# A selective scan read out by tokens: TensorE transpositions that add in PSUM, and more of the scan's inputs made by ScalarE

## The diff under test

The sum over the states is now kept by tokens: `accumulate` is four transpositions of 128x128 blocks that add in PSUM, and the skip term and z are made by tokens too. The gated product is turned back by four transpositions (`turn_g`) and a ScalarE copy (`take_g`) ahead of the output projection. In the second half nine steps instead of three have no VectorE product, and there ScalarE multiplies the turned u by B (`scale_u`, two instructions of 128x256 from PSUM), which TensorE transposes into the bank. The first output projection stands at step 3 instead of 2, its sum into the residual at step 4 instead of 3; behind the scan, the second stands behind two units of the experts. Two GpSimd pieces move by a step.

```diff
-    BY_PE = (8, 10, 12, 13, 14, 15, NS + 3, NS + 5, NS + 7)
+    BY_PE = (8, 10, 12, 13, 14, 15, NS + 3, NS + 5, NS + 7, NS + 9, NS + 11, NS + 12, NS + 13, NS + 14, NS + 15)
...
+        scaled_u = [tile[:].rearrange("p k t -> p (k t)").rearrange("p (t d) -> p t d", t=TB) for tile in (sp_in, hT)]
+        by_token = yps[:].rearrange("p k t -> p (k t)").rearrange("p (t d) -> p t d", t=TB)
+        gated = g[:].rearrange("p k t -> p (k t)").rearrange("p (t d) -> p t d", t=TB)
+        gT = hn[:].rearrange("p t d -> p (t d)").rearrange("p (k t) -> p k t", k=KD)
...
             for n in range(NS - 1):
                 read_out(1, n)
-                if n == 3:
+                if n == 2:
+                    split.low(pool, 1)
+                if n == 4:
                     ffn.scales(pool, 0)
-                    split.low(pool, 1)
...
+            def z_by_token(h, t):
...
+                for k in range(KD):
+                    mm = nc.tensor.matmul(bank_of(h, Z)[:, t * D:(t + 1) * D], hT_of[h][:, k, t * P:(t + 1) * P],
+                                          w_in[:, 1, k, :], start=(k == 0), stop=(k == KD - 1))
...
                 for t in range(TB):
                     for k in range(KD):
...
+                        else:
+                            mm = nc.tensor.transpose(bank[:, k, t * P:(t + 1) * P], scaled_u[at % 2][:, t, k * P:(k + 1) * P],
+                                                     ident[:])
                 mm.then_inc(s_B, 1)
 
             def accumulate(step):
...
-                nc.tensor.matmul(yps[:].rearrange("p k t -> p (k t)"), ident[:],
-                                 hc[:, step % NHC].rearrange("p k t -> p (k t)"), start=(n == 0),
-                                 stop=(n == NS - 1)).then_inc(s_hcu, 1)
+                for t in range(TB):
+                    for k in range(KD):
+                        mm = nc.tensor.matmul(by_token[:, t, k * P:(k + 1) * P], hc[:, step % NHC, k, t * P:(t + 1) * P],
+                                              ident[:], is_transpose=True, start=(n == 0 and t == 0 and k == 0),
+                                              stop=(n == NS - 1), skip_group_check=True)
+                mm.then_inc(s_hcu, 1)
...
+            def turn_g(h):
+
+                pe.wait_ge(s_g, h + 1)
                 for k in range(KD):
...
+                    for t in range(TB):
+                        mm = nc.tensor.transpose(bank_of(h, GT)[:, k * TH + t * P:k * TH + (t + 1) * P],
+                                                 gated[:, t, k * P:(k + 1) * P], ident[:])
+                mm.then_inc(s_full, 1)
 
             def out_proj(h):
-                pe.wait_ge(s_g, h + 1)
+                pe.wait_ge(s_hT, 2 * KD + h + 1)
...
+            def fill():
+                keep_busy(nc, front[1][:, 0:P], ident, 3)
+
+            ffn_pieces = {1: lambda: turn_g(0), 3: lambda: out_proj(0), 4: lambda: (accumulate_skip(1), fill()), 6: lambda: fill(),
...
             accumulate(2 * NS - 1)
+            experts(1, 1)
+            turn_g(1)
+            experts(1, 2)
             out_proj(1)
-            experts(1, 1)
-            experts(1, 2)
             experts(1, 3)
...
+            def scale_u(step):
+
+                n, at = step - NS, BY_PE.index(step)
+                act.wait_ge(s_full, full(1, UT))
+                act.wait_ge(s_inj, operand(B_TURNED, 1))
+                act.wait_ge(s_B, BY_PE[at - 2] + 1)
+                for t in range(TB):
+                    ins = nc.scalar.activation(scaled_u[at % 2][:, t, :], bank_of(1, UT)[:, t * D:(t + 1) * D], ACT.Copy,
+                                               scale=b_turned[:, 1, t, n:n + 1])
+                ins.then_inc(s_inj, 1)
...
+            pieces = {0: lambda: split.high(act, 1), 1: lambda: scale_u(NS + 5), 2: lambda: (take_g(0), split.high(act, 2), ssd.rates(act)),
+                      3: lambda: scale_u(NS + 7), 4: lambda: split.high(act, 3),
+                      5: lambda: (ffn.take_zT(act, 0, 2), scale_u(NS + 9)), 6: lambda: split.high_ssd(act, 0),
+                      7: lambda: (scale_u(NS + 11), split.high_ssd(act, 1)), 8: lambda: scale_u(NS + 12),
+                      9: lambda: scale_u(NS + 13), 10: lambda: scale_u(NS + 14),
+                      11: lambda: (scale_u(NS + 15), tables.load(tables.SILU), ffn.silu(act, 0, 0), ffn.silu(act, 0, 1)),
...
+            take_g(1)
             ffn.silu(act, 1, 1)
...
-                if n == 3:
+                if n == 4:
                     add_output(0)
                     ffn.statistics(dve, 0)
```

More of the change, by code:

```diff
@@ L703, in phase_mamba_ffn @@
     NCQ = 4
-    HT, XC, CV, Z, DBC, DT, BT, UT = range(8)
+    HT, XC, CV, Z, DBC, DT, BT, UT, GT = range(9)
     WARM_UP = 12
-    BY_PE = (8, 10, 12, 13, 14, 15, NS + 3, NS + 5, NS + 7)
+    BY_PE = (8, 10, 12, 13, 14, 15, NS + 3, NS + 5, NS + 7, NS + 9, NS + 11, NS + 12, NS + 13, NS + 14, NS + 15)
     with ExitStack() as ctx:
@@ L784, in phase_mamba_ffn @@
         s_full = sem("front_full")
-        s_hT = sem("hT_ready")
+        s_hT = sem("hT_then_turned_g_ready")
         s_xc = [sem(f"xc{h}_ready") for h in range(2)]
@@ L823, in phase_mamba_ffn @@
         bias.whole = g[0:bias.E + 2]
-        u_turned = (g[:].rearrange("p k t -> p (k t)"), y2[:].rearrange("p k t -> p (k t)"))
+        u_turned = g[:].rearrange("p k t -> p (k t)")
         b_diag = hT[:].rearrange("p i (k t) -> p i k t", k=TB)
+        scaled_u = [tile[:].rearrange("p k t -> p (k t)").rearrange("p (t d) -> p t d", t=TB) for tile in (sp_in, hT)]
+        by_token = yps[:].rearrange("p k t -> p (k t)").rearrange("p (t d) -> p t d", t=TB)
+        gated = g[:].rearrange("p k t -> p (k t)").rearrange("p (t d) -> p t d", t=TB)
+        gT = hn[:].rearrange("p t d -> p (t d)").rearrange("p (k t) -> p k t", k=KD)
         def dve_injects(step):
@@ L834, in phase_mamba_ffn @@
         operands = [(B_TURNED, 0), (U_TURNED, 0), (DIAGONAL, 8), (DIAGONAL, 10), (DIAGONAL, 12), (DIAGONAL, 13), (DIAGONAL, 14),
-                    (B_TURNED, 1), (DIAGONAL, 15), (U_TURNED, 1)] + [(DIAGONAL, step) for step in BY_PE if step >= NS]
+                    (B_TURNED, 1), (DIAGONAL, 15)] + [(DIAGONAL, step) for step in BY_PE if step >= NS]
         def operand(kind, of):
@@ L840, in phase_mamba_ffn @@
         front_banks = ({HT: front[0][:], XC: front[1][:], CV: front[0][:], Z: spare[:],
-                        DBC: front[0][:], DT: front[1][:], BT: front[0][:], UT: front[0][:]},
+                        DBC: front[0][:], DT: front[1][:], BT: front[0][:], UT: front[0][:], GT: front[1][:]},
                        {HT: Bps[:, 1].rearrange("p i t -> p (i t)"), XC: mix_bank[:],
                         CV: turn_bank[:], Z: front[1][:], DBC: front[0][:], DT: front[1][:],
-                        BT: spare[:], UT: spare[:]})
+                        BT: spare[:], UT: spare[:], GT: mix_bank[:]})
         halves = {(0, HT, 1): Bps[:, 0, 0], (0, XC, 1): yps[:, 0], (0, CV, 1): mix_bank[:, 0:TH]}
         order = [(0, HT, 0), (0, HT, 1), (0, XC, 0), (0, XC, 1), (0, CV, 0), (0, CV, 1), (1, HT), (0, DBC), (0, DT), (0, BT), (0, Z),
-                 (1, XC), (0, UT), (1, CV), (1, Z), (1, DBC), (1, BT), (1, DT), (1, UT)]
+                 (1, XC), (0, UT), (1, CV), (1, Z), (1, DBC), (1, BT), (1, DT), (1, UT), (0, GT), (1, GT)]
         def bank_of(h, use):
@@ L969, in _ @@
                 read_out(1, n)
-                if n == 3:
+                if n == 2:
+                    split.low(pool, 1)
+                if n == 4:
                     ffn.scales(pool, 0)
-                    split.low(pool, 1)
                 if n == 5:
                     split.low(pool, 2)
-                if n == 7:
+                if n == 6:
                     split.low(pool, 3)
@@ L1004, in transposes, with in_proj @@
                             mm.then_inc(s_full, 1)
-            def in_proj(h, use, m, ks=range(KD)):
-                if use == Z and h == 1:
-                    pe.wait_ge(s_delta, KD)
[L1011 to L1018, removed]
+            def in_proj(h, m):
+                if h == 0:
+                    pe.wait_ge(s_wi, 16)
+                for k in range(KD):
+                    pe.wait_ge(s_hT, KD * h + k + 1)
+                    mm = nc.tensor.matmul(half_of(h, XC, m), w_in[:, 0, k, m * P:(m + 1) * P], hT_of[h][:, k, :],
+                                          start=(k == 0), stop=(k == KD - 1))
+                if h == 0 or m == KD - 1:
+                    mm.then_inc(s_full, 1)
+            def z_by_token(h, t):
+                if h == 1:
+                    pe.wait_ge(s_delta, KD)
+                pe.wait_ge(s_hT, KD * (h + 1))
+                pe.wait_ge(s_wz, 16)
+                for k in range(KD):
+                    mm = nc.tensor.matmul(bank_of(h, Z)[:, t * D:(t + 1) * D], hT_of[h][:, k, t * P:(t + 1) * P],
+                                          w_in[:, 1, k, :], start=(k == 0), stop=(k == KD - 1))
+                if t == TB - 1:
```

(76 more changed lines are left out.)

## What the kernel has to compute

```python
xz = h @ in_proj_w.T
xc, z = jnp.split(xz, 2, axis=-1)
xc = _silu(causal_conv4(xc, conv_w) + conv_b)
dBC = xc @ x_proj_w.T                      # delta (64), Bm (16), Cm (16)
delta = _softplus(delta @ dt_proj_w.T + dt_proj_b)
deltaA = jnp.exp(delta[..., None] * A)     # 16 states per channel
BX = (delta * xc)[..., None] * Bm[:, :, None, :]
hs = scan over tokens of h = deltaA * h + BX
y = jnp.einsum('blhn,bln->blh', hs, Cm) + D * xc
out = y * _silu(z) @ out_proj_w.T
return x + out
```

## Where the time went without the edit

| | before |
|---|---|
| time, median of 3 | 215.34 us (215.28 to 215.83) |
| profiled execution | 216.65 us, span 214.9 us on the slowest core |
| spans of the 8 cores | 211.9 to 214.9 us |
| granted TensorE clock, mean of each core | 0.992 to 0.999 |
| busy in the span: TensorE matmul | 191.0 us, 89% |
| VectorE | 163.0 us, 76% |
| ScalarE | 120.5 us, 56% |
| GpSimd | 102.1 us, 48% |

### One profiled run, no edit

How to read it: one execution, slowest core, us unless ns; L and a number is a source line. 1 busy time by engine, 2 the same in 40 slices (tenths; PEclk the granted TensorE clock), 3 DMA queues, 4 the chain that set the end, 5 groups by cost and what they waited for, 6 DMA issues and landing times. The chain is left out here.

```text
span 214.9 us, 3764 instructions; the slowest of 8 cores (211.9 to 214.9 us)
## 1 busy us (share of the span) xinstructions
PE 191.0 (89%) x1279; PEld 131.9 (61%) x1279; DVE 163.0 (76%) x397; ACT 120.5 (56%) x243; POOL 102.1 (48%) x141
## 2 busy tenths in 40 slices
PE   6897899999989789796989988989988997997982
PEld 6785677666646433342566557548878996864641
DVE  2255998688899999998898877899998394277452
ACT  2377799999599995620234544678512351225240
POOL 7244468776976898455295522130894002012101
PEclk9999999999999999999999999999999998899999
DMA  7896696540331303000000000000111111000000
GB/s 100 258 287 230 92 313 161 161 114 6 98 82 25 88 3 98 2 0 0 0 0 3 2 0 5 0 0 0 21 19 18 21 19 15 0 3 2 0 24 24
DMA packets 14525, 12.32 MB, mean 57 GB/s; under 512 B 10406, under 2 KB 11818, under 8 KB 14506
## 3 DMA queue, kind: packets, MB, share of 16 engines
q1 hardware_dynamic: 14506, 12.08, 22.1%
HBM read 11.25 MB, written 0.29 MB: 54 GB/s over the span
## 5 line engine op out<-in xcount | busy, mean ns | idle before, releaser
L935 POOL TENSOR_TENSOR shared_region<-shared_region,m_c_sb 128x512 f32<-128x512 f32 x31 | 39.4, 1274 | 13.7 <-DVE shared_region L1483 8.9
L1113 PE MATMUL m_yps<-shared_region,ident 128*128 128x512 f32 x64 | 32.8, 597 | 1.0 <-DVE shared_region L1502 0.6
L1304 ACT ACTIVATE shared_region<-m_delta,m_a_neg 128x256 f32<-128x256 f32 x64 | 27.9, 497 | 3.6 <-DVE shared_region L1483 2.3
L532 ACT ACTIVATE f_s<-m_front,scale_back 128x512 f32<-128x512 f32 x12 | 8.1, 686 | 18.6 <-PE m_front L483 18.6
L664 DVE SCALAR_TENSOR_TENSOR f_acc<-f_s,f_gate,f_acc 128x256 f32<-128x256 f32 x30 | 14.8, 493 | 2.5 <-ACT f_s L532 1.5
L1483 DVE TENSOR_TENSOR_SCAN shared_region<-shared_region,m_carry,m_Bps 128x256 f32<-128x256 f32 x22 | 15.4, 735 | 0.8
L1113 PEld LDWEIGHTS m_yps<-shared_region,ident 128*128 128x128 f32 x64 | 11.3, 191 | 6.8 <-POOL shared_region L935 2.6
L1483 DVE TENSOR_TENSOR_SCAN shared_region<-shared_region,m_Bps 128x256 f32<-128x256 f32 x22 | 13.7, 670 | 0.8 <-issue 0.3
L480 PE MATMUL m_front<-f_parts,f_zh 128*128 128x512 f16 x48 | 14.3, 378 | 0.0
L1973 POOL TENSOR_TENSOR s_rr<-s_ms,shared_region 128x1 f32<-128x1 f32 x2 | 1.1, 538 | 26.3 <-DVE s_ms L2639 26.3
L431 POOL TENSOR_TENSOR f_rr<-f_ss,f_half 128x1 f32<-128x1 f32 x6 | 3.6, 597 | 18.7 <-ACT f_sq L550 18.7
(11 more groups left out here) (426 smaller groups left out, 516.5 us busy)
## 6 DMA issues: line engine op xcount, KB each, us to landing
m_c_sb<-m_c_rows SPq DMA_DIRECT2D x8, 512.0 KB, 5.0
split_whole<-in_L_ffn_expert_w SPq DMA_DIRECT2D x4, 512.0 KB, 9.8
s_w_in<-in_L_attn_b_W_in SPq DMA_DIRECT2D x2, 656.0 KB, 10.2
m_w_conv<-in_L_attn_a_conv_w SPq DMA_DIRECT2D x2, 512.0 KB, 7.4
x_res<-in_L_attn_a_x SPq DMA_DIRECT2D x2, 256.0 KB, 6.0
m_w_in<-in_L_attn_a_in_proj_w SPq DMA_DIRECT2D x2, 256.0 KB, 8.7
s_w_out<-in_L_attn_b_W_out SPq DMA_DIRECT2D x1, 512.0 KB, 10.4
m_w_out<-in_L_attn_a_out_proj_w SPq DMA_DIRECT2D x1, 256.0 KB, 9.9
```

Of the source, the lines that this page charges most:

```text
L532: nc.scalar.activation(self.s[:, q, EB * j:EB * (j + 1), :].rearrange("p e n -> p (e n)"), self.h_bank(unit), ACT.Silu, scale=self.scale.b ...
L935: nc.gpsimd.tensor_tensor(hc[:, step % NHC], hs[:, step % NHS], bc_mid(c_sb[:, quad % 2, n % NCQ, :], KD), ALU.mult).then_inc(s_hc, 1)
L1113: nc.tensor.matmul(yps[:].rearrange("p k t -> p (k t)"), ident[:], hc[:, step % NHC].rearrange("p k t -> p (k t)"), start=(n == 0), stop=( ...
L1304: ins = nc.scalar.activation(dA[:, step % NDA, m, :], delta[:, h, m, :], ACT.Exp, scale=a_neg[:, m, n:n + 1])
```

## Expected

The prediction took VectorE to set the pace in the scan's second half and TensorE to be nearly full in the first. Its terms, -4.2 -1.2 +0.8 +1.8 = -2.8 us, gave 212.5 us, range 210.0 to 215.0.

## Timing with the edit

Change in run time: +1.4%.

The changed kernel took 218.95 us, median of 4 runs (218.62 to 219.75), against 215.59 us for the kernel before beside it; the ratio is 1.0142 with a 95% interval from 1.0074 to 1.021. Measured again, beside the last experiment, it took 219.63 us against 214.72 us, ratio 1.0229 [1.0174, 1.0283]. The kernel became slower, by 3.4 and by 4.9 us, and both intervals lie above 1. The first four experiments ran on another chip, where the changed kernel was not run; the kernel before took 214.60 us there, so their times can be set beside the 219.63 us with some care. One of the seven executions of the kernel with the activations first (308.58 us, at a granted clock of 0.56 to 0.66) and one of the kernel before beside it (1075.93 us) were slow ones and are left out of the medians.

What follows compares the result with a forecast made beforehand.

Steps and rivals of the forecast that it cites:

- VectorE sets the pace in the second half; six products of 0.77 us leave the path, 4.2 us of it kept: Second-half scan: six VectorE products go, 4.6 us off the path, 4.2 kept because scans come close to GpSimd's read-out.
- ScalarE's later activations hold TensorE: 0.8 us: Second half: ScalarE's added copies mostly fit its hole from 80 to 98 us; later expert activations can hold TensorE, +0.8 us.
- TensorE is nearly full in the first half, so shorter accumulations give 1.2 us: First half: TensorE busy 34.47 of 35.50 us; transpositions free some 0.4 us a step, for a gain of 1.2 us.
- Freed TensorE time is at worst worth nothing: TensorE: not a written term; some 0.4 us a step freed in the first half, no cost of freed time counted.
- The turned gate and the two units ahead of the projection bring the sum 2.5 us later, of which 0.7 comes back: Behind the scan: residual's sum some 2.5 us later against the gate, part given back by units done earlier: +1.8 us.
- The strongest way to the other side: Second-half scan: late scaled u makes VectorE wait about 0.5 us in nine steps, gate's way costs 3 us: 216.5 us; slower 0.10.

Runs made afterwards that it cites:

- the last experiment: Changed kernel with two expert activations ahead of two products of u with B, and turn and projection ahead of two expert units: 215.69 us, ratio 1.0027.
- The first four experiments: Changed kernel with, separately: two activations moved ahead, 216.80 us; projection ahead of the units, 217.11; six states back on VectorE, 220.13; pause filled by matmuls, 216.44.

## Afterwards

### Why the prediction was wrong

It said 212.5 us, range 210.0 to 215.0, and faster with 0.80. The time was 218.95 us, and slower. The main cause of the missed forecast: ScalarE reached the activation that frees the experts' bank 2.7 us later (90.02 for 87.33 us on core 4), so TensorE, which works through its list in order, stood 3.08 us in front of an expert unit with two of the scan's last injections behind it, and its clock then ran at half speed for some 5 us. The scan of the second half took 39.20 us for 38.64, where the forecast's terms made it about 35.2. With the two activations moved ahead of two products of u with B on ScalarE, and nothing else changed, it took 35.57 us and the kernel 216.80 us (1.0101 of the kernel before beside it); the changed kernel took 218.95 us (1.0142) and, measured again, 219.63 us (1.0229). The second cause is the way from the gate to the sum into the residual, 5.27 us for 2.85. The forecast had this delay and expected the shorter scan to outweigh it; as the scan became no shorter, these 2.4 us are most of the slowdown against the kernel before.

- **VectorE sets the pace in the second half; six products of 0.77 us leave the path, 4.2 us of it kept.** The mechanism was right. With the activations moved, the scan was 3.1 us shorter than before, about the 3.4 that the forecast's terms for it give (4.2 less 0.8). In the changed kernel itself nothing of it was left, since VectorE waited 1.75, 1.53 and 1.96 us, 5.2 us together, at three places where it had not waited.
- **ScalarE's later activations hold TensorE: 0.8 us.** This is the step that failed; in the scan it cost some 3.6 us. The place was named, the size was not worked out from the order of the lists: the expert units share two banks, so the third waits for the first activation, which stood behind six more products of 0.7 us each and a table load of 1.28 us. The forecast laid this work into ScalarE's free time from 80 to 98 us, 9.6 us of it, but only 2.33 us of that lay ahead of this activation. And the price of a stop was taken as the stop alone. With the pause filled by eleven matmuls that nobody reads the scan took 36.92 us and the kernel 216.44 us: the unit started only 0.3 us earlier, but what followed ran at the full clock (1.00 for 0.61 from 88 to 96 us on core 4). With the projection put ahead of the units, one core waited 3.12 us and kept its clock, with a scan of 36.87 us, and another waited 3.15 us and lost it, with 39.27 us. So the larger part of this loss, 2.3 to 2.4 of 3.6 us, was the clock, which the forecast left out, and a wait of this length does not lower it every time. The Trainium skill, "TensorE: Matmul & The Clock Gate", section "HAM oscillation — how this bites in real kernels", tells of a kernel whose waits for DMA drop the clock, so that the next work starts slow; in the changed kernel the same happened behind a wait for ScalarE, of 3.08 us, with four transpositions at 1.06 us behind it for 0.60 ahead of it.
- **TensorE is nearly full in the first half, so shorter accumulations give 1.2 us.** They gave 0.2 us at most (the second half's first scan at 59.55 and, measured again, 59.72 us for 59.77; the cores of one run lie over 1 us apart there). TensorE's busy time from 24 to 59 us fell by 5.1 us on core 4 (33.94 to 28.84), but VectorE had waited for it only 1.3 us there, besides 1.3 us that the trace puts down to no other engine. What kept the rest, VectorE's own 30 us or the chain to the second u, no run separates. A high busy share was read as a limit.
- **Freed TensorE time is at worst worth nothing.** The forecast did not say so but counted so. It can cost. With six of the nine states back on VectorE the waits in the scan were gone (38.07 us), yet the kernel took 220.13 us, 1.0244 of the kernel before: TensorE paused at the scan's end, the clock fell in six of eight cores, and the way from the gate to the sum became 6.95 us. The kernel before had the full clock in every core from 24 to 130 us. The Trainium skill, "TensorE: Matmul & The Clock Gate", section "Part 4: PE-mode transpose", says that transpositions do not count as busy for the clock in the same way as other matmuls; here low clocks are found where the sum is made by transpositions, but with pauses too, and no run separates the two. With the pauses short, transpositions ran at the full clock: from 88 to 96 us it was 1.00 in all cores with the activations moved.
- **The turned gate and the two units ahead of the projection bring the sum 2.5 us later, of which 0.7 comes back.** The delay was right, 2.42 us. That part of it comes back is the second step that failed, 0.7 us in size. Nothing came back: from that sum to the end it is 109.44 us for 109.38. With the projection ahead of the units the way was 4.19 us and the rest 109.35 us, so 1.1 of the 2.4 us is the order; the other 1.3 us comes with the turn and the copy.
- **The strongest way to the other side**, 216.5 us, had VectorE waiting for late products of u with B in all nine steps. Only the last two were late, and not for want of ScalarE's products but because the injections stood behind the held expert unit.

With both orders changed the kernel took 215.69 us, 1.0027 [1.0002, 1.0053] of the kernel before. Beside it the changed kernel took 219.63 us, so the two orders explain 3.9 of the 4.9 us lost there. Some 1.3 us of longer way for the turn and the copy at the full clock (4.18 for 2.85), and clock falls in half of the cores, stand against a scan that is 2.9 us shorter; how they share the rest stays open.

### What to carry to other kernels

When work moves to an engine with free time on average, write down its list from there to the next thing that another in-order engine waits for, and look for what stands behind that wait: here one bank freed 2.7 us late stopped injections that were ready. Price a stop of TensorE together with the slow stretch that may follow it, here 2.3 us of 3.6, and ask of work that is taken off TensorE whether the engine will then pause. A hole can be tested cheaply: fill it with matmuls that nobody reads, and see which part of the loss was the clock.

### What the runs showed of the hardware

- Work added to TensorE made the kernel faster: with eleven matmuls of 2.62 us together in the pause the granted clock was 1.00 instead of 0.61 from 88 to 96 us on core 4, the scan 36.92 us for 39.20, and the time 216.44 us for 218.95 and 219.63 us.
- A wait of the same length did not always lower the clock: 3.12 us left it full in one core (1.00 from 92 to 96 us) and 3.15 us was followed by a clock of 0.50 in another core of the same run.
- The cores of one run differ in where the clock falls. In the kernel before, the length of the second half's scan is the same within 0.04 us on all cores (38.63 to 38.67); after, it is 38.69 to 39.69 us (37.84 to 39.73 measured again), and the time is that of the slowest core.
- Four fp32 transpositions of 128x128 that add in PSUM took 0.60 us at the full clock, where the same sum as one fp32 matmul of 512 columns took 1.02 us in two passes.
